# First attention's scores in fp32 on 32 array rows a head, in place of bf16 parts put in place by selection products

## The chip, the cores and the metric

One Trainium2 chip, 8 cores, one launch. Every core runs the same program on its own rows; no core waits for another. The time is device microseconds of the slowest core. It is the median of three runs.

## The reference, cut to what matters

The model is a small sandwich: an attention layer A between two layer norms on 512 tokens of width 128 (4 sequences), then six layers of windowed attention and a gated feed-forward part, then a norm and a sum. The change is in A alone:

```python
q_r = apply_rope(x @ wqr + bqr, cos, sin)          # 128 columns; k_r likewise from wkr
q = gelu(q_r).reshape(b, s, 16, 8)                 # 16 heads of 8 columns
k = gelu(k_r).reshape(b, s, 16, 8)
v = (gelu(x @ wkv + bkv) @ wv + bv)                # width 128
scores = einsum('bhqd,bhkd->bhqk', q, k) / sqrt(8) # causal mask, softmax, times v
out = out.reshape(b, s, 128) @ wo + bo
```

## The kernel before, in words

A core owns 384 query tokens (SEQ) and sees 512 key tokens (TOKENS): a prefix of 128 tokens and its own 384. Even cores mask the prefix.

**Front.** SP loads x, the identity, the projection constants (semaphore proj_in), the other constants (consts_in), then the weights of layer 0. DVE and POOL normalise x, TensorE turns it (L884), ScalarE copies it (L506). Four fp32 projection products (L894) make q and k twice, once with the halves swapped for the rope; a fifth (L895) the 32 latent columns of v. DVE adds the bias and multiplies by the rope tables (L648, L651). ScalarE takes Gelu of the latent (L514, where it loads its table) and of q and k (L517) into a_qk, [128 features, 384 + 512 tokens] fp32. TensorE makes v (L899), DVE adds its bias (L666).

**Parts and placement.** DVE splits a_qk into three bf16 parts (L654 to L660). Six bf16 products of parts stand for one fp32 product, so a head of 8 features takes 48 array rows, one mask row (MASK_ROW) and three rows for the maximum (MAX_ROW). Two heads lie at rows 0 and 64 (a pair). The selection matrices a_sel are built from the identity by POOL (L439) and ScalarE (L510). For each of the 8 pairs, six products (L911) put q's and k's parts on their rows, ScalarE writes a_qpl (L522) and DVE a_kpl (L673), both bf16.

**Attention, in 4 groups of 2 pairs.** For a group, six steps (max_step: 3 query tiles x 2 pairs) score with queries as output rows (L936, 512, 384 or 256 key columns, two heads beside each other) and add the causal mask (L939, a product of identity and mask over 128 columns). DVE reduces each to its negated maximum (L690), then splits the maxima in three parts (L700, L702). TensorE turns them (L972), DVE adds them to q as rows of a_qaug (L709). Then eight steps (exp_step: 4 key tiles x 2 pairs) score with keys as output rows (L949), ScalarE takes Exp (L531), POOL clears the part above the diagonal (L456), and TensorE multiplies by v for four heads on 32 array columns each (L962, mix_heads, fp32). The result is turned (L884, turn_out) and normalised by DVE (L680, L682).

**What orders the work.** Every engine runs its own list in order, with waits on counted semaphores. TensorE's list in pass i is, for n in 0..7: maximum step n of group i, exp step n of group i - 1, and after n = 3, 5, 7 a mix of group i - 1; turn_out of group i - 2 at n = 2; behind n = 7 the turned maxima of group i and the last mix. The scores go through a ring of three PSUM slots of two banks (a_ring); a slot is free when its reader is done.

**Behind it** are the output product (L999), two norms, the first layer's vo product (L1006, fp32 on 64 rows, two halves) and the six layers, whose steps are planned lists. Of these the prediction uses L1104 and L1115, the windowed scores on 64 array rows, and POOL's L484.

Of the kernel before, what the change touches and what calls it, by code (L numbers as in the profile page):

```python
# [118 lines left out]
def sandwich_kernel(nc, x, wqr, bqr, wkv, bkv, wkr, bkr, wv, bv, wo, bo, w_qk, w_vt, w_o, qk_scale, w1, w2, ffn_vec,  # L119
                    c_ident, c_rope, c_causal, c_band, c_sel, c_sel_rows, c_rot, c_rows, out):  # L120
    ctx = ExitStack()
    with ctx:
# [13 lines left out]
        row_bias = sb("row_bias", [P, 3])  # L136
# [53 lines left out]
        a_parts = sb("a_parts", [P, 3, SEQ + TOKENS], BF16)  # L190
        a_sel = sb("a_sel", [P, 2, 3, A_PAIRS, P], BF16)
        a_qpl = sb("a_qpl", [P, A_PAIRS, SEQ], BF16)
        a_kpl = sb("a_kpl", [P, A_PAIRS, TOKENS], BF16)
        a_qaug = sb("a_qaug", [P, 2, 2, SEQ], BF16)
        a_nmax = sb("a_nmax", [P, TT, 4])
        a_left = sb("a_left", [P, TT, 4])
        a_mpad = sb("a_mpad", [P, TT, 2, P], BF16)
# [7 lines left out]
        a_rest = free[:, 1024:1024 + SEQ + TOKENS]  # L205
# [30 lines left out]
        set_up, casts, a_sel_clear = sem("set_up"), sem("casts"), sem("a_sel_clear")  # L236
# [3 lines left out]
        a_vproj, a_vdone, a_split, a_sel_made = sem("a_vproj"), sem("a_vdone"), sem("a_split"), sem("a_sel_made")  # L240
        a_placed, a_qput, a_kput = sem("a_placed"), sem("a_qput"), sem("a_kput")
        a_scored, a_max, a_msplit, a_mturned, a_aug = sem("a_scored"), sem("a_max"), sem("a_msplit"), sem("a_mturned"), sem("a_aug")
# [64 lines left out]
        SET_UP = 11  # L307
        PROJ_CONSTS, CONSTS = 7, 10
        ROUNDS = [(0, TK), (1, TK), (1, TK)] + [(1 + t, 2 + t) for t in range(TT)]

        def selections(which):

            by_head = ident_bf[:, :].rearrange("p (c e d) -> p e c d", e=2, d=A_HD)
            rows = [(HD * e + A_HD * slot, e, part) for e in range(2) for slot, part in enumerate((Q_PART, K_PART)[which])]
            return [(a_sel[:, which, part, :, row:row + A_HD], by_head[:, e, :, :]) for row, e, part in rows]
# [22 lines left out]
        def exp_step(n):  # L338

            kt = n // 2  # L340
            return kt, n % 2, P * max(kt - 1, 0)
# [18 lines left out]
        def _(sync):  # L360
# [5 lines left out]
            for dst, src in ((a_wq, wqr), (a_wk, wkr), (rope, c_rope), (a_bias[:, 0:2], bqr), (a_bias[:, 2:4], bkr), (a_wkv, wkv), (a_bkv[:, :], bkv)):  # L366
                sync.dma_start(dst, src).then_inc(proj_in, 16)
            for dst, src in ((a_wv, wv), (bv_rows, bv.partition_broadcast(P)), (row_bias[:, :], c_rows), (causal, c_causal), (sel_rows, c_sel_rows),
                             (a_wo, wo), (bo_rows, bo.partition_broadcast(P)), (band[:, :, :], c_band), (sel[:, :], c_sel),
                             (qk_scale_sb[:, :, :], qk_scale)):  # L370
                sync.dma_start(dst, src).then_inc(consts_in, 16)
# [48 lines left out]
        def _(gpsimd):  # L420
# [3 lines left out]
            nc.gpsimd.memset(a_sel[:, 0, :, :, :], 0.0).then_inc(set_up, 1)  # L424

# [8 lines left out]
            ln_rsqrt(0)  # L434

            pool.wait_ge(casts, 1)
            pool.wait_ge(set_up, 3)
            for dst, src in selections(0):
                nc.gpsimd.tensor_copy(dst, src).then_inc(a_sel_made, 1)  # L439
# [61 lines left out]
        def _(scalar):  # L501
            act = Sequencer(scalar)

            act.wait_ge(a_turned, 1)
            nc.scalar.activation(a_xt, ps[:, 0, :], ACT.Copy).then_inc(a_copied, 1)  # L506
            act.wait_ge(casts, 1)
            act.wait_ge(a_sel_clear, 1)
            for dst, src in selections(1):
                nc.scalar.activation(dst, src, ACT.Copy).then_inc(a_sel_made, 1)  # L510
            act.wait_ge(proj_in, 16 * PROJ_CONSTS)

            act.wait_ge(a_proj, 5)
            nc.scalar.activation(a_ckv, ps[0:A_DC, 5, :], ACT.Gelu, bias=a_bkv[:, 0:1]).then_inc(a_gelu, 1)  # L514
# [3 lines left out]
            act.wait_ge(consts_in, 16 * CONSTS)  # L518
            for pair in range(A_PAIRS):

                act.wait_ge(a_placed, pair + 1)
                nc.scalar.activation(a_qpl[:, pair, :], ps[:, 2 * (pair % 4), 0:SEQ], ACT.Identity, bias=row_bias[:, 0:1]).then_inc(a_qput, 1)  # L522
# [93 lines left out]
        def _(vector):  # L616
# [18 lines left out]
            nc.vector.memset(a_sel[:, 1, :, :, :], 0.0).then_inc(a_sel_clear, 1)  # L635
# [9 lines left out]
            for n, (cols, at) in enumerate(spans):  # L645
                for sw, buf in ((0, t_cos), (1, t_sin)):
                    dve.wait_ge(a_proj, 2 * n + sw + 1)
                    nc.vector.scalar_tensor_tensor(out=buf[:, cols], in0=ps[:, 1 + 2 * n + sw, 0:TOKENS - at], scalar=a_bias[:, 2 * n + sw:2 * n + sw + 1],  # L648
                                                   in1=rope[:, sw, at:], op0=ALU.add, op1=ALU.mult).then_inc(a_rope, 1)
# [3 lines left out]
            dve.wait_ge(a_gelu, 3)  # L653
            nc.vector.tensor_copy(a_parts[:, 0, :], a_qk).then_inc(a_split, 1)  # L654
            dve.wait_ge(a_split, 1)
            nc.vector.tensor_tensor(a_rest, a_qk, a_parts[:, 0, :], ALU.subtract).then_inc(a_split, 1)
            dve.wait_ge(a_split, 2)
            nc.vector.tensor_copy(a_parts[:, 1, :], a_rest).then_inc(a_split, 1)
            dve.wait_ge(a_split, 3)
            nc.vector.tensor_tensor(a_parts[:, 2, :], a_rest, a_parts[:, 1, :], ALU.subtract).then_inc(a_split, 1)  # L660

            dve.wait_ge(consts_in, 16 * CONSTS)
            dve.wait_ge(a_vproj, 1)
            dve.wait_ge(set_up, 5)
            v_heads = a_vrow[:, :, 0:A_ROW * A_HEADS].rearrange("p t (h d) -> p t h d", d=A_ROW)[:, :, :, 0:A_HD]
            nc.vector.tensor_tensor(v_heads, ps[:, 6, :].rearrange("p (t h d) -> p t h d", t=TK, d=A_HD),  # L666
                                    bv_rows.rearrange("p (h d) -> p h d", d=A_HD).unsqueeze(1).to_broadcast([P, TK, A_HEADS, A_HD]), ALU.add).then_inc(a_vdone, 1)
            nc.vector.tensor_copy(causal_bf[:, :], causal).then_inc(casts, 1)
            nc.vector.tensor_copy(sel_rows_bf[:, :, :], sel_rows).then_inc(casts, 1)
            for pair in range(A_PAIRS):  # L670
                dve.wait_ge(a_placed, pair + 1)
                for col, keys in ((1, slice(0, PREFIX)), (2, slice(PREFIX, TOKENS))):
                    ins = nc.vector.tensor_scalar(a_kpl[:, pair, keys], ps[:, 2 * (pair % 4) + 1, keys], row_bias[:, col:col + 1], None, ALU.add)  # L673
                ins.then_inc(a_kput, 1)
# [9 lines left out]
            for i in range(GROUPS + 1):  # L684
                if i < GROUPS:
                    for n in range(MAX_STEPS):
# [3 lines left out]
                        nc.vector.tensor_reduce(a_nmax[:, qt, 2 * pair:2 * pair + 2], slot[:, :, 0:PREFIX + P * (qt + 1)], AX.X, ALU.max, negate=True).then_inc(a_max, 1)  # L690

                    part = [a_mpad[:, :, :, :].rearrange("p t c (e r) -> p t c e r", e=2)[:, :, :, :, MAX_ROW + k] for k in range(3)]
                    whole, rest = (a.rearrange("p t (c e) -> p t c e", e=2) for a in (a_nmax[:, :, :], a_left[:, :, :]))
                    dve.wait_ge(a_max, MAX_STEPS * (i + 1))
                    dve.wait_ge(a_mturned, i)
                    for k, (dst, src) in enumerate(((part[0], None), (rest, part[0]), (part[1], None), (part[2], part[1]))):
                        dve.wait_ge(a_msplit, 4 * i + k if i or k else 0)
                        whole_now = whole if k < 2 else rest
                        if src is None:
                            nc.vector.tensor_copy(dst, whole_now).then_inc(a_msplit, 1)  # L700
                        else:
                            nc.vector.tensor_tensor(dst, whole_now, src, ALU.subtract).then_inc(a_msplit, 1)  # L702
                if i >= 2:
                    normalise(i - 2)
                if i < GROUPS:
# [3 lines left out]
                    nc.vector.tensor_tensor(a_qaug[:, i % 2, :, :], a_qpl[:, 2 * i:2 * i + 2, :], slot[:, :, 0:SEQ], ALU.add).then_inc(a_aug, 1)  # L709
# [168 lines left out]
        def _(tensor):  # L878
            pe = Sequencer(tensor)
            pe.wait_ge(ident_in, 16)  # L880
# [7 lines left out]
            turn_tiles(ps[:, 0, :], n_tok[:, :, :].rearrange("p t d -> p (t d)"), a_turned)  # L888
# [3 lines left out]
            for n, (w, at) in enumerate(((a_wq, PREFIX), (a_wk, 0))):  # L892
                for sw in range(2):
                    nc.tensor.matmul(ps[:, 1 + 2 * n + sw, 0:TOKENS - at], w[:, sw, :], a_xt[:, at:], start=True, stop=True).then_inc(a_proj, 1)  # L894
# [278 lines left out]

PAIRED = np.arange(HD).reshape(2, HD // 2).T.ravel()

def positions(core):
# [97 lines left out]
```

## Time and profile before

| | |
|---|---|
| median of 3 runs | 630.14 us (630.02 to 630.38) |
| the profiled execution | 630.49 us; span of its slowest core 628.8 us |
| PE / DVE / ACT / POOL busy | 80% / 64% / 49% / 31% of the span |
| granted TensorE clock, mean of the slowest core | 0.887 |
| first score product of A | 37.44 us |
| last normalise of A ends | 88.9 us |

Busy shares are averages over stages with different limits. The first 100 us hold the front and attention A; the six layers fill the rest. Matmul ends are modelled, so busy time of PE includes some latency.
### The profile page before, as it was taken

The page shows a single profiled execution, that of the slowest core. Times are in us where ns is not written, and L with a number is a line of the kernel's source. Part 1 is how long each engine was busy: PE and PEld are TensorE (multiplying, and loading weights), DVE is VectorE, ACT ScalarE, POOL GpSimd, SP SyncE. Part 2 cuts the span into 40 slices and gives each one's busy share as a digit, 9 for nine tenths or more (in the row PEclk, how much of TensorE's full clock was granted, in tenths as well). Part 3 has the DMA queues.
Part 4 walks back from the last instruction along what each step waited for, and adds up shares of the span by engine and source line. Part 5 has one row for each costly group of instructions (what it writes and reads, how often), then busy time and mean ns, then how long its engine had stood idle before and what let it go on. Part 6 is the DMA issues. An engine that isn't in the chain of part 4 may idle for free.

```text
span 628.8 us, 12868 instructions; the slowest of 8 cores (622.8 to 628.8 us)
## 1 busy us (share of the span) xinstructions
PE 500.1 (80%) x5065; PEld 335.1 (53%) x5065; DVE 405.1 (64%) x1027; ACT 310.2 (49%) x625; POOL 197.2 (31%) x225
## 2 busy tenths in 40 slices
PE   3679975769889698896979988798978989787573
PEld 2222234537577465765648565675746666364442
DVE  3576626668677767768577586766867675685403
ACT  2225451154565646656365564646456564655420
POOL 6001222243261414506143251514235141432201
PEclk9776787789899899979899797997989989897886
DMA  7500001501133011331121410215103101010000
GB/s 153 174 2 1 1 1 51 185 34 70 42 126 103 34 52 52 119 100 51 36 68 66 137 69 26 77 43 158 59 12 101 36 33 36 33 70 1 2 0 13
DMA packets 31545, 38.15 MB, mean 61 GB/s; under 512 B 4142, under 2 KB 20428, under 8 KB 30716
## 3 DMA queue, kind: packets, MB, share of 16 engines
q1 hardware_dynamic: 31484, 37.32, 18.6%
q8 instruction: 40, 0.66, 0.5%
q14 instruction: 21, 0.17, 0.1%
HBM read 18.24 MB, written 0.20 MB: 29 GB/s over the span
## 4 chain that ended last, share of the span: by engine, by line
PE 65%; DVE 16%; ACT 12%; issue 4%; POOL 1%; DMA 1%; DVEq 0%; POOLq 0%; ACTq 0%; SPq 0%
PE ps L1126 12%; PE ps L1132 11%; PE ps L1064 10%; PE ps L1115 6%; PE ps L1155 5%; PE ps L1006 3%; ACT L607 3%; PE ps L884 3%; DVE rnorm L742 2%; DVE arena L775 2%; DVE a_nmax L690 2%; PE ps L911 2%; ACT gate L607 2%; PE ps L962 2%; PE ps L1104 2%
## 5 line engine op out<-in xcount | busy, mean ns | idle before, releaser
L484 POOL TENSOR_TENSOR prob<-prob,rnorm 128x512 f32<-128x512 f32 x36 | 37.7, 1048 | 231.7 <-DVE prob L808 231.7
L1064 PE MATMUL ps<-xs,w_qk_sb 128*128 128x128 f32 x576 | 90.8, 307 | 21.6 <-DVE xs L846 16.0
L775 DVE TENSOR_TENSOR arena<-ps,rot_l 128x512 f32<-128x512 f32 x144 | 95.1, 673 | 8.5 <-PE ps L1064 8.5
L1126 PE MATMUL ps<-pt,xtk 128*128 128x512 f32 x144 | 92.5, 758 | 6.4 <-ACT pt L581 6.4
L1064 PEld LDWEIGHTS ps<-xs,w_qk_sb 128*128 128x128 f32 x576 | 78.6, 212 | 28.3 <-DVE xs L846 18.1
L586 ACT ACTIVATE arena<-ps 128x512 f32<-128x512 f32 x72 | 43.0, 598 | 102.5 <-PE ps L1126 102.5
L1132 PE MATMUL ps<-arena,vo 128*128 128x128 f32 x576 | 69.1, 278 | 0.7 <-ACT arena L586 0.7
L1132 PEld LDWEIGHTS ps<-arena,vo 128*128 128x128 f32 x576 | 65.7, 192 | 3.1 <-ACT arena L586 1.5
L800 DVE TENSOR_TENSOR k_hat<-k_hat,ps 128x1024 f32<-128x1024 f32 x18 | 22.0, 1221 | 65.0 <-PE ps L1095 65.0
L553 ACT ACTIVATE arena<-ps 128x512 f32<-128x512 f32 x72 | 43.1, 599 | 39.0 <-DVE arena L775 39.0
L581 ACT ACTIVATE pt<-pt_away 32x256 f32<-32x256 f32 x144 | 59.7, 415 | 2.1
L477 POOL TENSOR_TENSOR k_hat<-arena 128x512 f32<-128x512 f32 x36 | 45.0, 1271 | 9.0 <-DMA arena<-arena 9.0
L574 ACT ACTIVATE prob<-prob 128x512 f32<-128x512 f32 x36 | 22.7, 630 | 47.0 <-POOL prob L484 47.0
L477 POOL TENSOR_TENSOR q_hat<-arena 128x512 f32<-128x512 f32 x36 | 44.9, 1266 | 1.3 <-DMA arena<-arena 1.3
L488 POOL TENSOR_TENSOR prob<-prob,sinv 128x512 f32<-128x512 f32 x36 | 36.8, 1042 | 21.9 <-DVE sinv L815 21.9
L1126 PEld LDWEIGHTS ps<-pt,xtk 128*128 128x128 f32 x144 | 29.7, 238 | 25.4 <-issue 20.5
L1115 PEld LDWEIGHTS ps<-k_hat,q_hat 64*32 64x32 f32 x2304 | 35.2, 110 | 14.8 <-issue 14.8
L1115 PE MATMUL ps<-k_hat,q_hat 64*32 64x64 f32 x2304 | 41.2, 223 | 0.0
L1155 PE MATMUL ps<-xn,w_sb 128*128 128x128 f32 (+1 forms) x216 | 31.2, 299 | 5.2 <-ACT xn L602 5.2
L493 POOL TENSOR_TENSOR v_rstd<-v_sum,minus_half 128x1 f32<-128x1 f32 x18 | 9.9, 549 | 77.5 <-DVE v_sum L852 77.5
L884 PE MATMUL ps<-ident,nsb 128*128 128x128 f32 x72 | 11.8, 287 | 25.9 <-ACT nsb L567 25.9
L860 DVE SCALAR_TENSOR_TENSOR gate<-ps,vec,gate 128x128 f32<-128x128 f32 (+1 forms) x54 | 17.0, 346 | 23.2 <-ACT gate L607 23.2
(144 smaller groups left out, 812.5 us busy)
## 6 DMA issues: line engine op xcount, KB each, us to landing
arena<-arena SPq DMA_DIRECT2D x144, 128.0 KB, 2.1
w_qk_sb<-in_dram SPq DMA_DIRECT2D x6, 1024.0 KB, 6.3
w_vt_sb<-in_dram SPq DMA_DIRECT2D x6, 512.0 KB, 5.2
w_o_sb<-in_dram SPq DMA_DIRECT2D x6, 512.0 KB, 6.5
w_sb<-in_dram SPq DMA_DIRECT2D x6, 341.0 KB
rot<-in_dram SPq DMA_DIRECT2D x1, 768.0 KB, 6.7
w_sb<-in_dram SPq DMA_DIRECT2D x6, 128.0 KB
arena<-in_dram SPq DMA_DIRECT2D x1, 512.0 KB, 5.0
```

What stands on the lines that cost most here:

```text
L477: nc.gpsimd.tensor_tensor(dst, t12[:, n, 0, :].rearrange("p (c n) -> p c n", n=P), t2[:, n, :].rearrange("p (c n) -> p c n", n=P), ALU.add ...
L484: nc.gpsimd.tensor_tensor(probs, probs, each_head(by), ALU.mult).then_inc(scaled.sem, 1)
L488: nc.gpsimd.tensor_tensor(probs, probs, each_head(sinv[:, u % 2, n, :]), ALU.mult).then_inc(p_normed.sem, 1)
L553: nc.scalar.activation(sq[:, n, :], ps_r[use_of("r", ("project", n, u))[0] % 2], ACT.Square).then_inc(squared.sem, 1)
L581: ins = nc.scalar.activation(pt[WIN * to:WIN * (to + 1), w % 2, heads], pt_away[WIN * w:WIN * (w + 1), heads], ACT.Copy)
L586: nc.scalar.activation(z[:, u % 2, :, WIN * n:WIN * (n + 1)], ps_z[n % 2].rearrange("p (h n) -> p h n", n=WIN), ACT.Copy).then_inc(z_copie ...
L775: nc.vector.tensor_tensor(t12[:, n, part, :].rearrange("p (c n) -> p c n", n=P), ps_r[use_of("r", ("project", n, u))[0] % 2].rearrange("p ...
L1064: ins = nc.tensor.matmul(ps_r[at % 2][:, P * j:P * (j + 1)], w_qk_sb[:, layer % 2, 4 * n + j, :], xs[:, WIN + P * tile:WIN + P * (tile + 1 ...
L1115: ins = nc.tensor.matmul(into, q_hat[rows, u % 2, c, WIN * w:WIN * (w + 1)], keys, start=False, stop=True, skip_group_check=True)
L1126: nc.tensor.matmul(ps_z[n % 2], xtk[:, u % 2, n // 2, n % 2, :], pt[:, n % 2, :], start=True, stop=True).then_inc(mixed.sem, 1)
L1132: ins = nc.tensor.matmul(ps_out, vo[:, layer % 2, h, :], z[:, u % 2, h, :], start=(h == 0), stop=(h == HEADS - 1))
L1155: ins = nc.tensor.matmul(ps_z[1 - half][0:rows, P * c:P * (c + 1)], w1_sb[:, layer % 2, FFN * half + lo:FFN * half + lo + rows], xn[:, :], ...
```

## The change

The weight columns, biases and rope tables of q and k are permuted on the host (BY_ROW), so that the 4 heads of a group lie on rows 8g to 8g + 7 of the four 32-row quarters: head j of group g on rows 32j + 8g. No parts, no selection matrices and no placement products are left. For each group one DVE or POOL operation makes a_qg from a_qk (all rows but the group's cleared, a one written on the mask row), and k's rows are copied twice, once for groups 0 and 1, once for 2 and 3 (mask row and maximum row written on rows that the groups leave free). The score products read 32 rows a head in fp32. The maxima stay fp32: DVE writes them straight into a_mpad, one transpose of three tiles turns them.

```diff
+def mask_row(group):
+    return 24 if group < 2 else 0
+WARM = 15
@@ buffers
-        a_parts, a_sel, a_qpl, a_kpl, a_qaug [P, 2, 2, SEQ] BF16, a_nmax, a_left, a_mpad [P, TT, 2, P] BF16
+        a_qg = sb("a_qg", [P, GROUPS, SEQ])
+        a_kg = sb("a_kg", [P, 2, TOKENS])
+        a_qaug = sb("a_qaug", [P, 2, SEQ])
+        a_mpad = sb("a_mpad", [P, 2, TT, P])
@@ helpers, used by DVE and POOL
+        def q_rows(eng, group):
+            at = 2 * group
+            return eng.tensor_scalar(a_qg[:, group, :], a_qk[:, 0:SEQ], head_rows[:, at:at + 1], head_rows[:, at + 1:at + 2], ALU.mult, ALU.add)
+        def k_rows(eng, half, keys, col):
...
@@ exp_step
-            return kt, n % 2, P * max(kt - 1, 0)
+            return kt, 1 - n % 2, P * max(kt - 1, 0)
@@ SP: one load more in proj_in (head_rows, behind rope), one fewer in consts_in (causal goes first there)
@@ POOL
-            (memset of a_sel; 12 copies of selections; a_mpad and a_vrow set behind them)
+            (a_mpad, a_vrow, xs, x1s, k_hat set ahead of the first ln_rsqrt)
+            pool.wait_ge(a_gelu, 1)
+            q_rows(nc.gpsimd, 1).then_inc(a_later, 1)
+            pool.wait_ge(a_gelu, 2)
+            for keys, col in ((slice(0, PREFIX), 1), (slice(PREFIX, TOKENS), 2)):
+                k_rows(nc.gpsimd, 1, keys, col).then_inc(a_later, 1)
+            for group in (2, 3):
+                q_rows(nc.gpsimd, group).then_inc(a_later, 1)
@@ ScalarE
+            nc.scalar.activation(early[:, :], early[:, :], ACT.Gelu)
-            (12 copies of selections; Gelu of the latent ahead of q and k; 8 copies to a_qpl)
+            (Gelu of q, of k, then of the latent)
@@ DVE
-            nc.vector.memset(a_sel[:, 1, :, :, :], 0.0).then_inc(a_sel_clear, 1)
+            nc.vector.memset(early[:, :], 0.0).then_inc(early_set, 1)
+            nc.vector.memset(warm[:, :], 1.0).then_inc(warm_set, 1)
-            (the four split steps, v's bias, both casts, 16 copies to a_kpl)
+            dve.wait_ge(a_gelu, 1)
+            q_rows(nc.vector, 0).then_inc(a_first, 1)
+            dve.wait_ge(consts_in, 16 * CONSTS)
+            nc.vector.tensor_copy(causal_bf[:, :], causal).then_inc(casts, 1)
+            dve.wait_ge(a_gelu, 2)
+            for keys, col in ((slice(0, PREFIX), 1), (slice(PREFIX, TOKENS), 2)):
+                k_rows(nc.vector, 0, keys, col).then_inc(a_first, 1)
-            (the four msplit steps of each group)
+            (v's bias behind the maxima of group 0, the cast of sel_rows behind its a_qaug)
-                    nc.vector.tensor_tensor(a_qaug[:, i % 2, :, :], a_qpl[:, 2 * i:2 * i + 2, :], slot[:, :, 0:SEQ], ALU.add).then_inc(a_aug, 1)
+                    nc.vector.tensor_tensor(a_qaug[:, i % 2, :], a_qg[:, i, :], slot[:, 0, 0:SEQ], ALU.add).then_inc(a_aug, 1)
@@ TensorE
+            pe.wait_ge(warm_set, 1)
+            for _ in range(WARM):
+                nc.tensor.matmul(ps[:, 5, :], warm[:, 0:P], warm[:, :], start=True, stop=True)
-            (48 placement products)
+            (the value projection, behind step 3 of group 0's maxima)
-                    rows = slice(HD * e, HD * e + MAX_ROW)
-                    nc.tensor.matmul(slot[:, e, 0:keys], a_qpl[rows, 2 * group + pair, P * qt:P * (qt + 1)], a_kpl[rows, 2 * group + pair, 0:keys],
+                    rows = slice(32 * (2 * pair + e), 32 * (2 * pair + e + 1))
+                    nc.tensor.matmul(slot[:, e, 0:keys], a_qg[rows, group, P * qt:P * (qt + 1)], a_kg[rows, group // 2, 0:keys],
                                      start=True, stop=False, skip_group_check=True)
-                    rows = slice(HD * e, HD * e + MAX_ROW + 3)
-                    ins = nc.tensor.matmul(slot[:, e, 0:SEQ - q0], a_kpl[rows, 2 * group + pair, P * kt:P * (kt + 1)], a_qaug[rows, group % 2, pair, q0:],
+                    rows = slice(32 * (2 * pair + e), 32 * (2 * pair + e + 1))
+                    ins = nc.tensor.matmul(slot[:, e, 0:SEQ - q0], a_kg[rows, group // 2, P * kt:P * (kt + 1)], a_qaug[rows, group % 2, q0:],
                                            start=True, stop=True)
-                for pair in range(2):
-                    for t in range(TT):
-                        ins = nc.tensor.matmul(slot[:, pair, P * t:P * (t + 1)], a_mpad[:, t, pair, :], ident_bf[:, :], start=True, stop=True)
+                for t in range(TT):
+                    ins = nc.tensor.transpose(slot[:, 0, P * t:P * (t + 1)], a_mpad[:, group // 2, t, :], ident[:, :])
```

Lines in brackets describe what stands there in several lines of code.

## Rows read from the trace of the kernel before

**Rows 1.** Cores: span and mean granted TensorE clock of the slowest and shortest.
```profile
core 3: 628.8 us, clock 0.887
core 4: 622.8 us, clock 0.883
```

**Rows 2.** Chain of waits in order of time, front: start us, us, what.
```profile
10.72 5.85 PE ps L894 x8
...
17.63 1.28 ACT L514
...
21.23 1.10 DVE arena L656
...
24.86 11.58 PE ps L911 x48
...
37.44 0.39 PE ps L936 x2
...
38.08 5.29 DVE a_nmax L690 x6
```

**Rows 3.** Timeline of the front: start us, us, engine, line, operation.
```profile
17.40 0.69 DVE L651 TENSOR_TENSOR arena<-arena 128x512 f32<-128x512 f32 x1
...
19.51 1.02 ACT L517 ACTIVATE arena<-arena 128x384 f32<-128x384 f32 x2
...
19.75 1.12 PE L899 MATMUL ps<-q_hat,w_o_sb 32*128 32x128 f32 x8 [2.20 <-ACT w_o_sb L514]
```

**Rows 4.** Timeline, DVE: the four a_qaug adds and the last normalise.
```profile
45.26 0.95 DVE L709 TENSOR_TENSOR a_qaug<-a_qpl,ps 128x768 bf16<-128x768 bf16 x1 [0.98 <-PE ps L972]
...
57.18 0.95 DVE L709 TENSOR_TENSOR a_qaug<-a_qpl,ps 128x768 bf16<-128x768 bf16 x1 [2.05 <-PE ps L972]
...
66.63 0.95 DVE L709 TENSOR_TENSOR a_qaug<-a_qpl,ps 128x768 bf16<-128x768 bf16 x1 [0.48 <-PE ps L972]
...
79.01 0.95 DVE L709 TENSOR_TENSOR a_qaug<-a_qpl,ps 128x768 bf16<-128x768 bf16 x1 [1.75 <-PE ps L972]
...
88.64 0.26 DVE L682 TENSOR_TENSOR k_hat<-ps,a_inv 128x96 f32<-128x96 f32 x1
```

**Rows 5.** Timeline, PE: value products, and one maximum step's neighbours.
```profile
50.36 1.51 PE L962 MATMUL ps<-arena,q_hat 128*32 128x384 f32 x8
...
51.80 0.40 PE L936 MATMUL ps<-a_kpl,a_qpl 49*128 49x256 bf16 x2
...
52.12 0.39 PE L939 MATMUL ps<-causal_bf,ident_bf 128*128 128x128 bf16 x2
...
55.41 1.08 PE L962 MATMUL ps<-arena,q_hat 128*32 128x256 f32 x8
...
64.27 0.85 PE L962 MATMUL ps<-arena,q_hat 128*32 128x384 f32 x8
...
65.51 0.64 PE L962 MATMUL ps<-arena,q_hat 128*32 128x256 f32 x8 [0.17 <-POOL arena L456]
```

**Rows 6.** Windows, core 3: length, busy by engine, PEclk, DMA share, GB/s.
```profile
25.00:30.00 5.00, 5.00 (x16) 2.02 (x15) 1.78 (x5) 1.05 (x2) 0.00 (x0) 0.54 0.38 104
...
45.20:50.30 5.10, 4.68 (x25) 1.17 (x24) 4.45 (x5) 2.44 (x3) 0.02 (x1) 0.50 0.00 0
...
57.00:66.10 9.10, 7.73 (x79) 2.73 (x77) 7.69 (x13) 5.59 (x9) 1.94 (x5) 1.00 0.01 2
...
70.60:79.00 8.40, 8.40 (x59) 2.34 (x60) 3.80 (x10) 3.27 (x6) 2.40 (x6) 0.50 0.00 0
...
119.00:124.50 5.50, 5.50 (x133) 4.29 (x134) 4.64 (x8) 0.60 (x1) 0.95 (x1) 0.50 0.30 96
```

**Rows 7.** Windows, core 0: the same columns.
```profile
71.60:85.10 13.50, 9.23 (x105) 3.40 (x102) 4.60 (x13) 7.39 (x14) 3.97 (x10) 1.00 0.00 1
```

**Rows 8.** Timeline, PE: the first layer's vo products.
```profile
90.95 2.48 PE L1006 MATMUL ps<-w_o_sb,w_vt_sb 64*128 64x128 f32 x29
```

**Rows 9.** Costliest groups of the page: POOL's fp32 operation on 512 columns.
```profile
L484 POOL TENSOR_TENSOR prob<-prob,rnorm 128x512 f32<-128x512 f32 x36 | 37.7, 1048 | 231.7 <-DVE prob L808 231.7
```

More of the change, by code:

```diff
@@ L305, in sandwich_kernel @@
         block = ctx.enter_context(nc.Block())
-        SET_UP = 11
-        PROJ_CONSTS, CONSTS = 7, 10
+        SET_UP = 10
+        PROJ_CONSTS, CONSTS = 8, 9
         ROUNDS = [(0, TK), (1, TK), (1, TK)] + [(1 + t, 2 + t) for t in range(TT)]
[L311 to L315, printed above, removed]
+        def q_rows(eng, group):
+            at = 2 * group
+            return eng.tensor_scalar(a_qg[:, group, :], a_qk[:, 0:SEQ], head_rows[:, at:at + 1], head_rows[:, at + 1:at + 2], ALU.mult, ALU.add)
+        def k_rows(eng, half, keys, col):
+            at = 8 + 3 * half
+            return eng.tensor_scalar(a_kg[:, half, keys], a_qk[:, SEQ + keys.start:SEQ + keys.stop], head_rows[:, at:at + 1], head_rows[:, at + col:at + col + 1], ALU.mult, ALU.add)
         def ln_done(rnd, tiles=None):
@@ L517, in _ @@
                 nc.scalar.activation(a_qk[:, cols], t_cos[:, cols], ACT.Gelu).then_inc(a_gelu, 1)
[L518 to L522, printed above, removed]
+            act.wait_ge(a_proj, 5)
+            nc.scalar.activation(a_ckv, ps[0:A_DC, 6, :], ACT.Gelu, bias=a_bkv[:, 0:1]).then_inc(a_gelu, 1)
             for i in range(GROUPS + 1):
@@ L689, in _ @@
                         dve.wait_ge(a_scored, MAX_STEPS * i + n + 1)
[L690 to L702, printed above, removed]
+                        if n == 0:
+                            dve.wait_ge(set_up, 3)
+                            dve.wait_ge(a_mturned, i)
+                        tops = a_mpad[:, i // 2, qt, :].rearrange("p (j r) -> p j r", j=4)[:, 2 * pair:2 * pair + 2, mask_row(i) + 1]
+                        nc.vector.tensor_reduce(tops, slot[:, :, 0:PREFIX + P * (qt + 1)], AX.X, ALU.max, negate=True).then_inc(a_max, 1)
+                if i == 0:
+                    dve.wait_ge(a_vproj, 1)
+                    dve.wait_ge(set_up, 4)
+                    v_heads = a_vrow[:, :, 0:A_ROW * A_HEADS].rearrange("p t (h d) -> p t h d", d=A_ROW)[:, :, :, 0:A_HD]
+                    nc.vector.tensor_tensor(v_heads, ps[:, 7, :].rearrange("p (t h d) -> p t h d", t=TK, d=A_HD),
+                                            bv_rows.rearrange("p (h d) -> p h d", d=A_HD).unsqueeze(1).to_broadcast([P, TK, A_HEADS, A_HD]), ALU.add).then_inc(a_vdone, 1)
                 if i >= 2:
@@ L983, in _ @@
                         score_for_max(i, n)
+                    if i == 0 and n == 3:
+                        project_v()
                     if i:
@@ L1164, in _ @@
             pe.wait_ge(set_up, SET_UP)
+            pe.wait_ge(casts, 4)
             pe.wait_ge(vo_copied, 4)
@@ L1225, in constants @@
             c_sel_rows[:, 2 * c + e, c, HD * e:HD * (e + 1)] = 1.0
-        c_rows[HD * e + MASK_ROW, 0] = 1.0
-        c_rows[HD * e + MASK_ROW, 1] = 0.0 if core % 2 else MASKED
-        c_rows[HD * e + MAX_ROW:HD * e + MAX_ROW + 3, 1:3] = 1.0
+    at = np.arange(P) % 32
+    c_rows = np.zeros((P, 14), f)
+    for group in range(GROUPS):
+        c_rows[:, 2 * group] = at // A_HD == group
+        c_rows[:, 2 * group + 1] = at == mask_row(group)
+    for half in range(2):
+        row = mask_row(2 * half)
+        c_rows[:, 8 + 3 * half] = (at != row) & (at != row + 1)
+        c_rows[at == row + 1, 9 + 3 * half:11 + 3 * half] = 1.0
+        c_rows[at == row, 9 + 3 * half] = 0.0 if core % 2 else MASKED
     return [np.eye(P, dtype=f), c_rope, causal, c_band.astype(f), c_sel, c_sel_rows.reshape(3 * HEADS, PAIRS, P),
```

118 lines of the change are left out of this document (37 added, 81 removed).

## The prediction

> **What bounds it now.** I read the cores first: the time is that of the slowest of eight, and they lie 6 us apart, all at about the same granted clock [rows 1]. Then the chain of waits in order of time over the first 45 us [rows 2]. Nothing there is idle by accident: one core walks through the projections, a table load, the split of q and k into three bf16 parts, 48 placement products (11.58 us), and only at 37.44 does TensorE start the first score product. Beyond that the ends of the four DVE adds that make a_qaug mark the groups [rows 4]: 46.21, 58.13, 67.58 and 79.96, and the last normalise ends at 88.90. So the three full groups take 11.9, 9.45 and 12.4 us, 33.75 together. The difference between them is not work but the level of TensorE's clock, 1.2 or 2.4 GHz: the windows show 0.50 granted from 45.2 and from 70.6, and 1.00 between [rows 6]. In the stretch from 70.6 PE is busy for all 8.40 us, at 1.00 for only 7.73 of 9.10. TensorE sets the pace when its clock is low, DVE and TensorE share it when it is high. The six layers behind 100 us are untouched by the change, so what the attention's end moves, the kernel's end moves.
>
> **What a column costs.** The product of the value rows (L962) is fp32, with four heads beside one another on separate columns of the array. Between its 384- and 256-column forms 128 columns cost 1.51 - 1.08 = 0.43 us at the low level and 0.85 - 0.64 = 0.21 us at the high one [rows 5]: 3.36 and 1.64 ns a column. bf16 columns cost a quarter: the pass of 256 columns at 51.80 is followed after 0.32 us by the mask product [rows 5], 0.21 by that quarter price and 0.11 for the change of shape. The 48 placement products have 21,504 columns and took 11.58 us [rows 2], between 8.8 (all high) and 18.1 (all low), as they should.
>
> A group has 2304 score columns per head pair before the maximum (512, 512, 384, 384, 256, 256) and 2304 behind it (four times 384, twice 256, twice 128). In bf16 that is 1.92 us for each set at low, 0.95 at high; in fp32 7.7 and 3.8. This holds only if the two heads of a pair still run beside each other. The nearest row is L1006, fp32 on 64 rows with a neighbour on the other 64: 29 recorded passes of 128 columns (of 32) spread over 2.48 us at the high level [rows 8], while one after another 32 passes at half of 1.64 ns a column would need 3.4. So fp32 on different rows does overlap, and I take full overlap; the other bound is none, twice the columns.
>
> **Front, the saving.** The projections, DVE's rope work and its add for k stay: that add ends at 18.09 [rows 3]. Gone behind it are the 1.28 us table load (now under the input DMA), the four split steps and the placement. New on the path: Gelu of k, 0.6 (the larger part of the 1.02 for both [rows 3]), and two head_rows operations of DVE over 512 columns from SBUF. Nearest is the 512-column add, 0.69 [rows 3]; I take 0.6, bounds 0.4 and 1.0. First score: 19.35, 18.1 us earlier. The idle products, 15 x 512 bf16 columns, need 3.2 to 6.4 us by the column prices, start at about 1.6 and end before the turns at 9: they cost nothing themselves. What they can give is the high level for the four projection products, half of their 5.85 us [rows 2]. But PE stands between them and the turns, so I count 0 here and 2.9 as the other end (first score at 16.4). The load of head_rows puts one issue more, 0.45 us, ahead of the last projection constants on SP's queue; they arrive during the copy at 10, and an overrun of a few tenths is the bound. The causal cast on DVE now waits for all constants, present at 14.45, before it is needed. POOL's row operations for later groups (five, at most 1.05 each by the nearest POOL row [rows 9]) lie under group 0's scores; without that cover group 1 would start up to 2 us late. load_vo waits for the value projection, now some 6 us later, and is used only at 91.
>
> **Group 0.** Before: 37.44 to 46.21, 8.8 us. After, at low: scores 7.7, masks 1.3, twelve changes of shape with an fp32 weight load 1.8, the value projection in the middle 1.7 (1.12 measured, at high [rows 3]), the last maximum and its signal 0.9, turn 0.85, add 0.6: 15 us, so a_qaug stands at 34.5. At high 9.3. The four msplit steps that vanish (0.9) are in this.
>
> **Full groups.** At low: scores 15.4, value products 3.9, masks 1.3, the two turns 1.3, about fourteen changes of shape 2.8: 24.7 us. At high: 7.6, 1.9, 0.65, 0.65 and some 3.5 with the waits: near 15 (lower bound 14, no waits). Before: 11.25 on average. DVE's 6.7 us a group is no longer near the pace. **Last group**: scores of consecutive steps stand on different row halves, so 9.5 at high, 13 at low, against 8.94.
>
> **The level of the clock** therefore decides. With all groups high the kernel gains; each of the 3 full groups at low costs 9.7 more. The nearest stretch to two heads on 2 x 32 rows at four passes is L1115: 64 rows. From 119.0 to 124.5 PE was busy for 5.50 of 5.50 us, mostly with it, and the granted clock stayed at 0.50 [rows 6]. From 17.6 to 24.86 PE had only the value projection [rows 2, 3], and 25 to 30 shows 0.54 [rows 6]; ahead of the new group 0 lies such a stretch of some 3 us. So I take group 0 and group 1 at low, and a rise at the end of group 1 or group 2, where steps 6 and 7 on different rows, value products and turns stand together. Cores differ in this: core 0 had 1.00 from 71.6 to 85.1, where core 3 had 0.50 at least up to 79.0 [rows 6, 7].
>
> The Trainium skill, in "TensorE: Matmul & The Clock Gate", section Part 3, says that one product on 32 rows takes as long as one on 128 and that the gain is only in tiles running side by side. Its measured four-tile gain would leave this kernel's two tiles a smaller one; the sum above goes by our rows.
>
> **Sum**, core 3: 34.5, group 1 at low 59.2, two groups at high 89.2, last 98.7, against 88.9: +9.8. With group 2 also low, 108.4: +19.5. The slowest of eight cores is likely one that rose late, though the late one need not be the slowest elsewhere: I take the middle, +14.6. The profiled execution took 630.49 (span 628.8); the median is 630.14, 0.35 lower. 630.5 + 14.6 = **645**; own range 638 to 654.
>
> **Rivals.**
> A, it ends faster (0.25): PE is now busy almost without a gap, and the level stays high from the front on. Then 16.4 + 9.3 + 45 + 9.5 = 80.2, 8.7 earlier; some core among eight pays the 2.9 of a low front: 630.5 - 5.8 = 624.7. It decides at the gap ahead of group 0 and in it. For it: the projections' own rise at 16 and the idle products. Against: the L1115 stretch. The skill's same page, Part 1, says that the gate follows how busy PE is, with half rate as the idle state; by that rule alone A would come, 624.7. The 5.50 of 5.50 at 0.50 speaks against it here.
> B, low throughout (0.17): 34.5 + 74.1 + 13 = 121.6, +32.7: 663.
> C, low only in group 0 (0.05): 34.5 + 45 + 9.5 = 89.0: 630.6, no change.
> D, the change does not do what it says: heads of a pair run one after the other in fp32 (0.03). At high 7.6 us more a group on top of C: 661, at low far beyond.
> Mishaps of single waits on the slow side of C: 0.03. The forecast keeps 0.47.
>
> **How the numbers follow.** About 0.2% (1.3 us) is what a measurement of this kernel can tell from no change. Faster is A, 0.25; same is C, 0.05; slower the rest, 0.70. The range reaches from A's time (622.5, with its bounds) to 661, leaving out half of B, D at low and small tails. Both signs hold weight, so it is wide; the likeliest case alone is 638 to 654.
>
> **What would show it.** First L936 at 16.4 to 19.4 (removal right); an L936 step of 512 columns 1.7 to 1.9 us at 0.50, 0.85 to 1.0 at 1.00 (column price; twice that is D); distances between the a_qaug adds near 24.7 or 15; PEclk 0.50 in groups 0 and 1. Wrong if the adds stand 15 us apart with 1.00 granted on all cores, or if the first score is behind 22.

## The result, and the profile after

Median 652.78 us of 4 runs (650.64 to 660.29), against 630.26 for the kernel before beside them: ratio 1.0377, 95% interval 1.0294 to 1.0461. The forecast was 645 in a range of 622.5 to 661. The profiled execution took 652.06. Medians and ranges here hold every run, while ratios leave out those in a slower state, with a lower clock on a die, that some executions of any kernel fall into.

The cores of the changed kernel come first, as in [rows 1]: span and mean granted clock.

```profile
core 0: 647.5 us, clock 0.856
core 1: 634.4 us, clock 0.877
core 2: 630.0 us, clock 0.890
core 3: 650.3 us, clock 0.854
core 4: 633.7 us, clock 0.880
core 5: 634.2 us, clock 0.872
core 6: 637.5 us, clock 0.865
core 7: 635.9 us, clock 0.880
```

Before, all eight lay within 6 us. Now six lie between 630.0 and 637.5 and two stand far behind, with the lowest clocks. The chain of waits of core 3 over the front (start us, us, what) answers to [rows 2]:

```profile
9.85 0.73 PE ps L869 x4
...
11.26 6.16 PE ps L879 x8
...
18.95 0.64 ACT arena L516
...
19.88 0.55 DVE a_kg L317
...
20.52 2.07 PE ps L914 x4
22.59 0.33 PE ps L917 x2
...
34.60 0.87 PE ps L950 x3
```

The first score product (L914) starts at 20.52, where it was 37.44: the front gives 16.9 us back. A step of 512 columns takes 2.07 us. The four a_qaug adds in the timeline, as [rows 4], then the last normalise:

```profile
35.51 0.55 DVE L689 TENSOR_TENSOR a_qaug<-a_qg,ps 128x384 f32<-128x384 f32 x1 [0.46 <-PE ps L950]
...
59.84 0.55 DVE L689 TENSOR_TENSOR a_qaug<-a_qg,ps 128x384 f32<-128x384 f32 x1 [4.49 <-PE ps L950]
...
85.71 0.56 DVE L689 TENSOR_TENSOR a_qaug<-a_qg,ps 128x384 f32<-128x384 f32 x1 [3.87 <-PE ps L950]
...
100.02 0.55 DVE L689 TENSOR_TENSOR a_qaug<-a_qg,ps 128x384 f32<-128x384 f32 x1 [1.80 <-PE ps L950]
...
109.64 0.26 DVE L664 TENSOR_TENSOR k_hat<-ps,a_inv 128x96 f32<-128x96 f32 x1
```

The full groups take 24.3, 25.9 and 14.3 us, and attention ends at 109.9, 21.0 later than before. What follows is unchanged: 540.4 us to the end of the span, 539.9 before. The windows say why the third full group differs (length, busy by engine, PEclk, DMA share, GB/s):

```profile
20.50:25.50 5.00, 4.98 (x14) 1.60 (x16) 1.44 (x2) 0.95 (x1) 1.73 (x3) 0.50 0.30 92
36.10:60.40 24.30, 24.30 (x105) 8.93 (x101) 6.87 (x8) 5.10 (x8) 2.40 (x6) 0.50 0.00 1
60.40:85.30 24.90, 24.90 (x97) 9.23 (x98) 6.15 (x8) 5.59 (x9) 2.39 (x6) 0.50 0.00 1
86.30:100.60 14.30, 14.07 (x106) 5.78 (x102) 6.70 (x9) 5.44 (x9) 2.39 (x6) 1.00 0.00 1
```

The first and third full groups are the same work, with 105 and 106 records on PE; only PEclk is 1.00 where it was 0.50. (The window from 60.4 stops where the clock rises, 1 us short of its group's end, so it holds 97.) PE had no gap in either low stretch. From every core's trace I took the same marks:

| core | first score | a_qaug adds end | attention ends | clock rises for good at |
|---|---|---|---|---|
| 0 | 16.1 | 30.4, 54.7, 80.3, 94.6 | 104.3 | 79.0 |
| 1 | 19.1 | 32.8, 56.6, 71.0, 85.6 | 94.9 | 55.3 |
| 2 | 16.1 | 30.7, 55.0, 69.5, 84.1 | 93.4 | 54.7 |
| 3 | 20.5 | 36.1, 60.4, 86.3, 100.6 | 109.9 | 85.3 |
| 4 to 7 | 16.5 to 20.1 | group 1 takes 24.0 to 24.3, group 2 14.3 to 14.6 | 94.2 to 95.9 | 55.0 to 57.1 |

("For good": until its attention is nearly done.) Every core is low through group 1. Two stay low through group 2 as well, and each pays about 11 us more for it.

### The profile page after: what moved, and what is told of

Its sections match the earlier page's. It is cut to its first block, busy times and chain, and to the rows that moved or that the text cites. A ratio compares the mean times of both kernels' runs of the same rounds, so it can differ in the third digit from the quotient of the medians.

```text
span 650.3 us, 12931 instructions; the slowest of 8 cores (630.0 to 650.3 us)
## 1 busy us (share of the span) xinstructions
PE 541.7 (83%) x5132; PEld 355.7 (55%) x5132; DVE 392.3 (60%) x995; ACT 303.0 (47%) x605; POOL 195.1 (30%) x217
## 4 chain that ended last, share of the span: by engine, by line
PE 68%; DVE 14%; ACT 12%; issue 4%; POOL 1%; DMA 1%; DVEq 0%; POOLq 0%; ACTq 0%; SPq 0%
PE ps L1106 12%; PE ps L1112 10%; PE ps L1044 10%; PE ps L1095 6%; PE ps L914 5%; PE ps L1135 4%; PE ps L927 4%; ACT L603 3%; PE ps L869 2%; DVE rnorm L724 2%; DVE arena L757 2%; PE ps L986 2%; PE ps L941 2%; ACT gate L603 2%; PE ps L1084 2%
## 5 line engine op out<-in xcount | busy, mean ns | idle before, releaser
L1044 PE MATMUL ps<-xs,w_qk_sb 128*128 128x128 f32 x576 | 92.8, 312 | 19.8 <-DVE xs L828 14.1
L1044 PEld LDWEIGHTS ps<-xs,w_qk_sb 128*128 128x128 f32 x576 | 80.4, 216 | 26.6 <-DVE xs L828 17.2
L676 DVE TENSOR_REDUCE a_mpad<-ps 128x2 f32<-128x1024 f32 (+2 forms) x24 | 23.0, 959 | 42.3 <-PE ps L917 42.3
L527 ACT ACTIVATE arena<-ps 128x768 f32<-128x768 f32 (+2 forms) x32 | 20.0, 651 | 59.7 <-PE ps L927 59.7
L1106 PEld LDWEIGHTS ps<-pt,xtk 128*128 128x128 f32 x144 | 29.6, 237 | 25.1 <-issue 20.2
L914 PE MATMUL ps<-a_kg,a_qg 32*128 32x512 f32 (+2 forms) x96 | 34.0, 793 | 2.1 <-DVE a_kg L317 2.1
```

The costliest lines, as they stand in the source:

```text
L914: nc.tensor.matmul(slot[:, e, 0:keys], a_qg[rows, group, P * qt:P * (qt + 1)], a_kg[rows, group // 2, 0:keys], start=True, stop=False, ski ...
L1044: ins = nc.tensor.matmul(ps_r[at % 2][:, P * j:P * (j + 1)], w_qk_sb[:, layer % 2, 4 * n + j, :], xs[:, WIN + P * tile:WIN + P * (tile + 1 ...
L1106: nc.tensor.matmul(ps_z[n % 2], xtk[:, u % 2, n // 2, n % 2, :], pt[:, n % 2, :], start=True, stop=True).then_inc(mixed.sem, 1)
```

## The experiments

**Theory 1**: TensorE's level decides, and two heads on 2 x 32 rows, however gapless, do not raise it; something that occupies all 128 rows does. **Rivals**: the columns are dearer at any level; the idle products or the order of the pairs cost the time; what was gained in the front has a price elsewhere.

**Idle products removed (e1).**

```diff
-            for _ in range(WARM):
-                nc.tensor.matmul(ps[:, 5, :], warm[:, 0:P], warm[:, :], start=True, stop=True)
```

> The changed kernel without its 15 idle products. Theory 1 (score products on 64 of the 128 rows leave the clock at the low level, idle products in front cannot help there): first score between 18 and 20.6 us, distances between the a_qaug adds still about 24.3 at low and 14.3 at high, one or two full groups at low; 652 us, within 4. Rival (the idle products are what brings any core up at all): every core has two or three full groups at low, 660 or more.

652.98 us (651.82 to 653.56), ratio 1.0354 (1.0339 to 1.0370), within the interval of the changed kernel. The first score stood at 18.7 to 20.5 on all cores; with the idle products, cores 0, 2 and 6 had it at 16.1 to 16.5. So they help some fronts and the total not at all. Cores 0, 1 and 5 were low for two full groups and ended attention at 107 to 108.7, the others at 94.5 to 96.4: how many cores rise late differs from run to run.

**A burst of 16 idle products on all rows (e2), the same burst on 64 rows (e7).** Both stand in turn_max of group 0, ahead of its wait for the maxima.

```diff
+                if group == 0:
+                    for _ in range(16):
+                        nc.tensor.matmul(slot[:, 1, :], warm[:, 0:P], warm[:, :], start=True, stop=True)
@@ e7 instead
+                        nc.tensor.matmul(slot[:, 1, :], warm[0:64, 0:P], warm[0:64, :], start=True, stop=True)
```

> The changed kernel with 16 more idle bf16 products of 512 columns on all rows between group 0's last score and the turn of its maxima. Theory 1 (a clock that has fallen does not rise in 64-row score products, but once up it stays): the burst takes 5 to 7 us, the granted clock reaches 1.00 in it on every core, the three full groups take 14.3 us each, attention ends at 93 to 95 on all cores, 637 us. Rival 2 (it is the fp32 passes, not the level, that keep the clock down: it falls again within group 1): full groups of 24, 657 to 660.

> The burst of e2 once more, with operands of 64 rows in place of 128: as many products, columns and microseconds, half the array rows. Theory 1 (occupied rows decide whether the clock rises): no rise in the burst, which takes 6.8 us at the low level; groups 1 and mostly 2 stay at 24.3; 656 to 660 us. Rival 5 (any stretch of products without a gap lifts the clock): the same as e2, a rise on every core and 635 us.

e2: 634.83 us (632.35 to 661.22), ratio 1.0054 (1.0034 to 1.0073). The clock rose on all eight cores between 29.4 and 37.5, in the burst or right behind it. The timeline of PE on core 5 of e2:

```profile
29.74 4.53 PE L950 MATMUL ps<-warm 128*128 128x512 bf16 x16
34.11 0.49 PE L953 MATMUL ps<-ident,a_mpad 128*128 128x128 f32 x3
34.53 1.13 PE L914 MATMUL ps<-a_kg,a_qg 32*128 32x512 f32 x4
```

And the same of e7, core 5:

```profile
30.93 7.00 PE L950 MATMUL ps<-warm 64*128 64x512 bf16 x16
37.86 0.90 PE L953 MATMUL ps<-ident,a_mpad 128*128 128x128 f32 x3
38.69 2.08 PE L914 MATMUL ps<-a_kg,a_qg 32*128 32x512 f32 x4
```

The windows of e7, core 5, over the burst and over group 1:

```profile
30.00:38.00 8.00, 8.00 (x23) 2.47 (x20) 1.53 (x3) 0.00 (x0) 0.00 (x0) 0.50 0.47 128
39.40:63.70 24.30, 24.30 (x105) 8.93 (x101) 6.86 (x8) 5.10 (x8) 2.40 (x6) 0.50 0.00 0
```

Same count, same columns, same place: with 128 rows the score step behind it takes 1.13 us, with 64 rows 2.08. PE was busy for 8.00 of 8.00 us and the granted clock did not move. None of e7's cores rose before 59.9. Its full low groups took 24 to 26 us, two cores had three of them, two had two, and it took 666.79 us (654.1 to 668.28). There is no ratio for it, and the reading rests on the rows of one execution, that of 668.28. The one of 654.1 agrees: seven of its eight cores took 637.0 or more, where in e2's runs of 632 to 635 none took over 633.3. e2's groups at the high level took 13.3, 14.6 and 14.6, and attention ended at 84.4 to 91.9. Theory 1 holds for the burst. It is no rule for any product on all rows: the masks (2.4 us of busy time) and value products (4.8 us) of the changed kernel's group 1 read 128 rows too, and on core 3 the level stayed low. What raises it at the end of group 1 or 2, and why on some cores later, no run isolates. e2 also says what the level is worth: with it up on all cores the kernel takes 18 us less (634.83 against 652.78), burst included. The burst took 4.5 to 6.1 us on the eight cores, which is likely why e2 doesn't beat the kernel before.

**bf16 for q and k (e3), bf16 with the order of the pairs undone (e10), and with the burst too (e12).** These three score less precisely: one pass on rounded values in place of fp32.

```diff
-        a_qg = sb("a_qg", [P, GROUPS, SEQ])
-        a_kg = sb("a_kg", [P, 2, TOKENS])
-        a_qaug = sb("a_qaug", [P, 2, SEQ])
+        a_qg = sb("a_qg", [P, GROUPS, SEQ], BF16)
+        a_kg = sb("a_kg", [P, 2, TOKENS], BF16)
+        a_qaug = sb("a_qaug", [P, 2, SEQ], BF16)
```

> a_qg, a_kg and a_qaug in bf16: one pass per column in place of four on the same 32 rows a head; q, k and the maxima's row are rounded to bf16, so the precision of the scores is left out. Theory 1 with the column prices of the prediction: full groups of 9.5 (high) to 11.5 (low), attention ends at 76 to 80 us, 618 us. Rival 3 (the change's cost is changes of shape, weight loads and waits, not the columns): full groups stay above 14, 630 or more.

> e3 (q, k and the augmented q in bf16, one pass a score product, less precise scores) with the order of the pairs undone. Theory (the lost overlap is a matter of two products side by side on other rows, whatever their type): e3's groups of 11.5 to 13.3 lose 1 to 2 us each, the attention ends 3 to 5 us earlier, 616. Rival (with one pass a column TensorE no longer sets the pace; DVE's maxima and the ring of three slots do): nothing changes, 619.8, ratio 0.983.

> e10 with the burst of 16 idle products on all 128 rows ahead of the first turn. Theory 1 (the level falls and rises with occupied rows): the cores rise before group 1, groups near 10 us in place of 12 to 13, attention ends near 66 on every core less the 1 to 2 us of the burst's own price: 613 to 615. Rival A (with bf16 the burst lifts the level but gaps, in which TensorE waits for DVE, let it fall again, as e3's cores fell back after 3.4 us at 1.00): groups as in e10, and the burst's price on top, 618 to 621. Rival B (DVE and the ring set the pace at both levels): the same time as e10 plus 2.

e3: 619.79 us (619.14 to 620.96), ratio 0.9832 (0.9816 to 0.9849), 2 us over its expectation. With a quarter of the column price the low level costs less. Attention ends at 68.2 to 75.9, earlier than the 76 to 80 expected, though a group at low takes up to 13.3, where 11.5 was expected. Core 2, at 1.00 from 35.0 to 48.6, did its second full group in 9.5. e10: 618.90 us, ratio 0.9775 (0.971 to 0.984), the lowest median of all, though its interval and e3's overlap and hold both expectations. Its groups took 11.8, 12.6 to 13.2 and 12.3 to 13.2, against e3's 11.5 to 11.9 and, but for core 2, 12.6 to 13.3. So the rival is nearer: the order is worth at most a few tenths of a us a group here. e12: 621.59 us, ratio 0.9809 (0.9746 to 0.9872), 0.6 us over rival A's numbers and 0.7 over rival B's. The windows of e12, core 0, speak for A, and e3's group of 9.5 at 1.00 against B, by which both levels would take the same time:

```profile
29.70:36.40 6.70, 4.70 (x41) 1.88 (x38) 5.14 (x6) 2.92 (x4) 0.42 (x1) 1.00 0.05 15
36.40:42.70 6.30, 6.17 (x49) 1.86 (x45) 1.89 (x3) 2.17 (x5) 1.99 (x5) 0.50 0.00 0
42.70:55.90 13.20, 12.34 (x82) 3.66 (x80) 6.47 (x10) 5.59 (x9) 2.40 (x6) 0.50 0.01 2
```

The burst raised the level to 1.00 at 29.6, but the bf16 scores behind it kept PE busy for only 4.70 of 6.70 us, and it fell at 36.4. In e2 the fp32 scores, on the same rows, stayed at 1.00 for more than 50 us. So what raises a low level and what keeps a high one are two questions. Gaps alone don't answer the second: in the kernel before, with bf16 scores on more rows (49 or 52 a head), PE was busy for only 9.23 of 13.50 us and the level stayed at 1.00 [rows 7]. No run tells gaps and rows apart here.

**Four heads side by side (e4), with the order of the pairs undone (e11), and e4 in bf16 (e8).** The maximum steps of both pairs stand next to each other with their masks behind both, then both exp steps. e8 scores less precisely, as e3.

```diff
+                for m in range(EXP_STEPS // 2):
+                    both = (2 * m, 2 * m + 1)
+                    ...
+                        for n in both:
+                            score_for_max(i, n)
+                        for n in both:
+                            mask_for_max(i, n)
+                    ...
+                        for n in both:
+                            score_for_exp(i - 1, n)
```

> The changed kernel with the maximum steps of both pairs issued next to each other and their masks behind, and both exp steps behind those, so that four heads can stand on the four row quarters at once. Theory 1 (rows decide both the rate and the level): a pair of 512-column steps takes about 1.9 us at low or 0.95 at high for all four heads; full groups of 11 to 13 us, level up by the end of group 1 on every core, attention ends at 72 to 82, 616 us. Rival 4 (fp32 passes on four quarters run one pair after the other): groups as in the changed kernel, 650.

> e4 (the maximum steps of both pairs next to each other, four heads on four row quarters side by side, masks behind) with the order of the pairs undone. Theory (what e4 lacked against its forecast of 616 was the order at the seam: exp step 2m+1 of one pair ahead of maximum steps of the other): the seam between the last exp step and the next maximum step lies on other rows now and overlaps, about 0.5 us a seam and 3 seams a group, 625 to 626. Rival (e4 is held by its three slots, since four heads take two slots at once, and a maximum step waits for DVE's reduction whatever rows it reads): 628, ratio 0.996.

> e3 and e4 together: bf16 operands (q, k and the maxima's row rounded, the precision of the scores left out) and four heads next to each other. Theory 1: the score products almost vanish (0.5 us per group and set at the high level), DVE's 6.7 us and the value products set the pace; groups of 8 to 10 us, attention ends at 60 to 66, 606 us. Rival 8 (too little PE work: the clock stays low and the ring of three slots holds the steps up): groups of 12 as in e3, 618.

e4: 628.19 us (627.45 to 628.85), ratio 0.9961 (0.9948 to 0.9974), so this order alone brings the fp32 kernel below the one before. Cores 4, 5 and 6 were never low from 14 to 17 us on, and every other core rose by 47.1, where the changed kernel's rose at 54.7 at the earliest. A full low group took 18.6. The size was missed by 12 us, and the timeline of PE on core 4 shows where:

```profile
29.15 0.92 PE L934 MATMUL ps<-a_qaug,a_kg 32*128 32x384 f32 x4 [0.36 <-DVE a_mpad L678]
30.29 0.93 PE L916 MATMUL ps<-a_kg,a_qg 32*128 32x384 f32 x8 [0.22 <-DVE a_mpad L678]
31.14 0.40 PE L924 MATMUL ps<-causal_bf,ident_bf 128*128 128x128 bf16 x4
31.47 1.92 PE L934 MATMUL ps<-a_qaug,a_kg 32*128 32x384 f32 x8
```

Eight passes of the maximum steps (L916) take 0.93 us, as long as four: four heads do run side by side. Eight passes of the exp steps (L934) take 1.92: two steps, one after the other. Three of the four such pairs in a group run one after the other. The likely cause is the ring, since four heads fill two of its three slots (PE is seen waiting for DVE's maxima twice), but no run had a fourth slot. e11: 629.32 us, ratio 0.9941 (0.9898 to 0.9983), groups of 12.3 and 13.4 on the cores at 1.00, as e4: the rival, no gain. e8: 621.77 us (618.37 to 658.04), ratio 0.9828 (0.9763 to 0.9893), no better than e3 (0.9832) and 16 us off its expectation; its groups of 12.6 to 13.9 are nearer to rival 8.

**The order of the pairs undone (e5), and with the burst (e9).**

```diff
-            return kt, 1 - n % 2, P * max(kt - 1, 0)
+            return kt, n % 2, P * max(kt - 1, 0)
```

> The changed kernel with the exp steps' pairs in the old order (pair 0 first). Theory 1: the exp step then stands on the rows of the maximum step ahead of it and not on those of the one behind it, the mask product on all rows lies between them anyway; low groups 24 to 25, high groups 14 to 15, 652 us within 4. Rival 6 (the order hides the fp32 weight loads): 0.1 to 0.2 us more in each of the 24 steps, 656.

> The changed kernel with two edits together: the burst of e2 (16 idle products on all 128 rows ahead of the first turn) and the order of the pairs undone as in e5. Theory 1 (occupied rows set the clock's level, and the change's reordering of the pairs costs overlap between an exp step and the maximum step behind it): every core is at 1.00 before group 1. Then group 1 takes about 13.3 and groups 2 and 3 about 13.3 in place of 14.6 (e5's high groups were 13.2 to 14.5), so the attention ends 2 to 3 us earlier than in e2's run (84.4 to 91.9): 632, and a ratio to the kernel before of 1.000 to 1.003. Rival (the overlap is worth something only at the low level, where TensorE is the pace): groups 14.6 as in e2, 635, ratio 1.005. Rival (e5's gain came from the clock, not the order): the same 635.

e5: 649.07 us (640.99 to 651.58), ratio 1.0196 (1.0114 to 1.0278), against 1.0377 with the new order. That ratio rests on two of the four runs; the medians of all are only 3.7 us apart, and 649.07 lies within the first expectation's 652 ± 4. So the total says little. The groups are what shows a gain, and neither expectation had it. The timeline of PE in e5, core 1, at the low level:

```profile
38.23 1.01 PE L927 MATMUL ps<-a_qaug,a_kg 32*128 32x384 f32 x2
38.67 1.01 PE L914 MATMUL ps<-a_kg,a_qg 32*128 32x384 f32 x2
39.03 0.85 PE L927 MATMUL ps<-a_qaug,a_kg 32*128 32x384 f32 x2
39.48 0.85 PE L914 MATMUL ps<-a_kg,a_qg 32*128 32x384 f32 x2
40.26 0.39 PE L917 MATMUL ps<-causal_bf,ident_bf 128*128 128x128 bf16 x2
...
43.60 1.22 PE L914 MATMUL ps<-a_kg,a_qg 32*128 32x256 f32 x4
44.76 0.39 PE L917 MATMUL ps<-causal_bf,ident_bf 128*128 128x128 bf16 x2
45.08 0.80 PE L927 MATMUL ps<-a_qaug,a_kg 32*128 32x256 f32 x2
45.09 0.80 PE L914 MATMUL ps<-a_kg,a_qg 32*128 32x256 f32 x2
45.67 0.64 PE L927 MATMUL ps<-a_qaug,a_kg 32*128 32x256 f32 x2
45.68 0.64 PE L914 MATMUL ps<-a_kg,a_qg 32*128 32x256 f32 x2
```

The changed kernel, core 3:

```profile
41.02 0.39 PE L917 MATMUL ps<-causal_bf,ident_bf 128*128 128x128 bf16 x2
41.34 1.65 PE L927 MATMUL ps<-a_qaug,a_kg 32*128 32x384 f32 x4
42.79 1.49 PE L914 MATMUL ps<-a_kg,a_qg 32*128 32x384 f32 x4
44.21 0.39 PE L917 MATMUL ps<-causal_bf,ident_bf 128*128 128x128 bf16 x2
```

In e5 exp step n (L927) reads other rows than maximum step n + 1 (L914) right behind it, and the four passes of each interleave: two steps of 384 columns take 2.03 us, from 38.23 to the mask at 40.26. In the changed kernel the two read the same rows and stand one after the other, and two such steps take 2.87 us, from 41.34 to 44.21. The mask (L917), on all 128 rows, closes each such pairing. Low groups took 20.3 and 22.4 to 22.9 in place of 23.9 to 24.3 and 25.6 to 25.9: about 4 and 3 us. e9: 631.52 us (629.19 to 645.22), ratio 0.9982 (0.9947 to 1.0017), against e2's 1.0054: groups of 11.8, 13.5 and 13.5 in place of 13.3, 14.6 and 14.6. So the order is worth 1.1 to 1.5 us a group at the high level too, and the changed kernel with both edits is level with the kernel before.

e5 also bounds theory 1. Four heads side by side in places did not lift the level at an earlier point of the work: four of its cores rose at 52.2 to 53.7, with the end of group 1 as before, and cores 1 and 6 stayed low through all three full groups, PE busy without a gap. e4, which does so in every maximum step, did.

**The front edits in the kernel before (e6)**: the early table load and 15 idle products added there.

> The kernel before with two parts of the change alone: the Gelu table loaded at the start and 15 idle products in front. Theory 1: the 1.3 us table load leaves the path, the idle products do nothing: 629.0 us, 0.1 to 0.3% under the kernel before. Rival 7 (the idle products lift the clock for the projections on the slowest core too): 3 to 4 us less, 626.5.

631.43 us (627.96 to 645.8), ratio 0.9994 (0.9961 to 1.0027). The first score came at 32.0 to 35.7, earlier than the 34.8 to 37.4 of before, but the interval holds both 2 us less and no change: inconclusive between these. It leaves out rival 7's 626.5.

## Why the prediction was right

The forecast case came, in the larger of its two forms. The stated range, 622.5 to 661, is wide and holds both signs, so the time in it says less than the steps do. The change itself was forecast at +14.6 and measured at +22.5, and one of the four runs (660.29) lay beyond the own range of 638 to 654. Its sum for one core with two low full groups, against core 3:

| step | predicted | measured |
|---|---|---|
| first score | 19.35 | 20.52 |
| group 0, at low | 15 | 15.5 |
| low full groups | 24.7 each | 24.3, 25.9 |
| high full group | 15 | 14.3 |
| last group, at high | 9.5 | 9.3 |
| attention ends | 108.4 | 109.9 |

**Column price.** It came from the value products' two widths [rows 5]. Steps of 512, 384 and 256 columns took 2.07, 1.65 and 1.22 us at low: 3.3 to 3.4 ns a column, as it said, and some 0.36 us for each step whatever its width. That part was left out of the marks for a 512-column step, so both levels came out over them: 2.07 against 1.7 to 1.9, and 1.13 in e2 against 0.85 to 1.0. The sum had a term for it, the changes of shape, at 0.15 to 0.2 us each. Rival D (heads one after the other) would be twice that and is out.

**Front.** Close in its parts and 1.2 us late: Gelu 0.64 against 0.6, k's rows 0.81 for the two operations (19.62 to 20.43) against 0.6; the projections began 0.5 later than before and took 6.16 us in place of 5.85. The idle products cost nothing (e1). The 2.9 us left as their other end came on three cores of eight (first score at 16.1 to 16.5), core 0 among them, and its later low group cost it four times as much.

**Level of the clock.** Groups 0 and 1 at low, a rise at the end of group 1 or 2: so it was on all eight cores. Rival A would need a rise ahead of group 0 that no core of the changed kernel kept. The stretch that spoke against it, PE busy for 5.50 of 5.50 us at 0.50 [rows 6], was the right one to read. The Trainium skill, in "TensorE: Matmul & The Clock Gate", section Part 1, has the gate follow how busy PE is. The runs disagree in one direction: PE was busy for 24.30 of 24.30 us at 0.50, and 16 products on 128 rows raised it where the same 16 on 64 rows did not. In the other they leave it open: in e12 the level fell where PE had gaps, while [rows 7] show as large a share of gaps without a fall.

**The term that was mis-sized** is the last step of the sum, the middle of one and two low full groups. It gave +14.6, where the late core's own sum was +19.5 (650.0); measured were +21.0 at the attention's end and +21.6 in the profiled execution, +22.5 in the medians. The argument for the middle was that the late core need not be the slowest elsewhere. But the cores' other differences are 6 us [rows 1], and a second low group costs 10 or more: the late core wins whatever else it has, and with eight cores at least one was late in this kernel's trace and in e1's, e5's and e7's.

**A step that was missed**: the exp steps' pair was listed in the diff and got no price. The prediction had the overlap of steps on different rows for the last group only. In the full groups the old order gives it as well, and the change removes it: 3 to 4 us for each low group, 1.1 to 1.5 for each high one. It lies in the measured groups unseen, since the 24.7 was summed with the steps one after the other, which is what the new order makes of them.

## What to carry to other kernels

Before removing products from TensorE, ask what the remaining ones occupy: fewer, narrower, gapless products can leave it at half speed, and then every column costs double. Where a level can change at a moment that differs between cores, price the slowest core with the latest moment, not the mean. And where tiles of few rows are used, put steps on different rows next to each other and full-array products (a mask) behind both. That it then takes enough buffers for both is likely, but not shown here.

## What the hardware showed unexpectedly

- **128 rows against 64.** 16 products of 512 bf16 columns raised the granted clock on 8 of 8 cores with 128 rows (also in e9, at 31.8 to 38.0, and e12, at 26.1 to 30.3) and on 0 of 8 with 64. Why rows count is not shown, only that in this burst they do. The bursts on 128 rows ran on two chips and that on 64 on a third, on which the cores of e5 rose at the end of a group as elsewhere.
- **A full-array product bounds the overlap of small tiles.** Four tiles of 32 rows interleave across two steps, passes starting 0.01 us apart, where no mask stands between. The Trainium skill, in "TensorE: Matmul & The Clock Gate", section Part 3, describes tiles on different rows as running together; e4 agrees, with 0.93 us for eight passes on four row quarters and 0.92 for four on two. (What the prediction takes from Part 3 on one product of 32 rows stands on that page in the section "Why this matters for your kernels".)
- **A third level.** Cores 0 and 1 were granted 0.8125 in stretches of e6 and e11, the other six never. The windows of e11, core 0, over groups 1 and 3:

```profile
25.60:39.20 13.60, 13.28 (x107) 4.93 (x99) 6.62 (x9) 5.10 (x8) 2.41 (x6) 0.81 0.19 50
...
58.00:72.60 14.60, 14.20 (x106) 5.31 (x102) 6.42 (x9) 5.53 (x9) 2.40 (x6) 0.81 0.00 1
```

  Core 3 of the same run did the first of these in 12.3 us at 1.00. In e11's trace cores 0 and 1 were the slowest, 629.3 and 628.9. The changed kernel's trace has no such stretch, so the level is no part of its loss.
